# Graph attention loop: the row multiply of an item at the end of its own step on VectorE

**Profiler page.** One profiled execution on the slowest core, in us unless ns is written; L12 is line 12 of the kernel. 1 busy time (PEld: TensorE's weight loads), 2 busy tenths in 40 slices (PEclk: granted clock), 3 DMA queues, 4 the chain that ended last, 5 costly groups with the idle time before them and its releaser, 6 DMA issues. The chain is left out here.

```text
span 1191.0 us, 29930 instructions
## 1 busy us (share of the span) xinstructions
PE 951.1 (80%) x8264; PEld 806.3 (68%) x8265; DVE 828.1 (70%) x1841; ACT 655.8 (55%) x1828; POOL 657.9 (55%) x627
## 2 busy tenths in 40 slices
PE   5818888898777777767769999771599999999993
PEld 3507777677565655545558899771498998998882
DVE  5548787676777767787889888749788555555551
ACT  4526767677576755645556666432386445444541
POOL 2057777777677776776780000000588777776631
PEclk9859999999889988998889999755699999999997
DMA  5445555555555565654400000372374323322324
GB/s 162 146 118 157 157 159 152 161 161 159 148 152 147 158 193 145 195 145 135 111 2 1 1 0 1 133 255 106 134 224 118 55 50 50 46 45 44 46 33 122
DMA packets 77003, 134.72 MB, mean 113 GB/s; under 512 B 15266, under 2 KB 47212, under 8 KB 76704
## 3 DMA queue, kind: packets, MB, share of 16 engines
q0 software_dynamic: 31360, 67.73, 23.8%
q1 hardware_dynamic: 43104, 62.92, 16.5%
q10 hardware_dynamic: 2416, 2.62, 0.7%
HBM read 114.94 MB, written 21.49 MB: 115 GB/s over the span
## 5 line engine op out<-in xcount | busy, mean ns | idle before, releaser
L736 POOL DMA_INDIRECT rows<-table,src_i x384 | 374.0, 974 | 140.0 <-issue 111.9
L1106 PE MATMUL ps_sum<-wx,sel 128*128 128x264 f32 x976 | 270.2, 424 | 84.1 <-DVE wx L810 83.6
L1106 PEld LDWEIGHTS ps_sum<-wx,sel 128*128 128x128 f32 x976 | 189.9, 205 | 132.2 <-DVE wx L810 101.7
L984 ACT ACTIVATE sel<-iota_n,dst_e 128x128 f32 x488 | 155.7, 392 | 188.7 <-PE ps_sum L1106 168.5
L810 DVE TENSOR_TENSOR wx<-rows,ps_am 128x1024 f32<-128x1024 f32 x122 | 148.4, 1217 | 43.1 <-ACT ps_am L993 40.8
L1297 ACT ACTIVATE e_hf<-e_ps_h,e_b 128x256 f32<-128x256 f32 (+1 forms) x256 | 93.3, 446 | 135.0 <-PE e_ps_h L1244 134.7
L1244 PE MATMUL e_ps_h<-e_xh,w 128*128 128x256 bf16 (+1 forms) x1024 | 153.8, 264 | 3.2 <-DVE e_xl L1324 3.0
L1258 PE MATMUL e_ps_y<-w,e_hh 128*128 x896 | 148.5, 273 | 0.5 <-issue 0.2
L1937 POOL DMA_INDIRECT sums<-e_y,dest_i x56 | 98.6, 1760 | 65.9 <-DVE e_y L2006 52.3
L209 POOL DMA_INDIRECT xin_rows<-tokens,token_i x56 | 74.8, 1335 | 96.7 <-DVE token_i L1835 77.1
L1258 PE MATMUL e_ps_y<-w,e_hl 128*128 x448 | 122.1, 273 | 0.0
(11 more groups left out here) (403 smaller groups left out, 1923.3 us busy)
## 6 DMA issues: line engine op xcount, KB each, us to landing
dst_all<-dst_f SPq DMA_DIRECT2D x98, 256.0 KB, 3.4
acc<-in_L_ffn_W_dram SPq DMA_DIRECT2D x12, 1024.0 KB, 5.5
rows<-table,src_i POOLq DMA_INDIRECT x392
w<-in_L_ffn_W_dram SPq DMA_DIRECT2D x4, 1024.0 KB, 11.4
tokens<-w SPq DMA_DIRECT2D x5, 640.0 KB, 9.1
sums<-acc SPq DMA_DIRECT2D x1, 3200.0 KB, 15.2
table<-agg SPq DMA_DIRECT2D x4, 660.0 KB, 4.3
acc<-in_x_dram SPq DMA_DIRECT2D x4, 640.0 KB, 9.1
```

The lines of the kernel that those rows point to most:

```text
L736: nc.gpsimd.indirect_dma_start(rows[:, slot, j, :], None, k.table, bass.IndirectOffsetOnAxis(ap=k.src_i[:, j, g:g + 1], axis=0)).then_inc( ...
L984: m = nc.scalar.activation(sel[:, i % RING, j, :], k.iota_n[:, bass.ds(b * P, P)], ACT.Abs, scale=-1.0, bias=k.dst_e[:, j, bass.ds(g, 1)])
L1106: m = nc.tensor.matmul(ps_sum[i % 2][:], sel[:, s, j, :], wx[:, s, j, :], start=(j == 0), stop=(j == JG - 1))
```

**Old kernel.**

- time, median of 3: 1199.55 us (1199.35 to 1200.07)
- profiled execution: time, span: 1192.73 us, 1191.0 us
- TensorE busy: 951.1 us (80%)
- VectorE busy: 828.1 us (70%)
- ScalarE busy: 655.8 us (55%)
- GpSimd busy: 657.9 us (55%)
- graph loop: first multiply, last add: 87.5 us, 597.97 us
- mean granted TensorE clock: 0.907

**Reference program.**

```python
h = (xn @ W).reshape(N, HEADS, HEAD_DIM)
a_src = jnp.einsum('nhd,hd->nh', h, att_src)
a_dst = jnp.einsum('nhd,hd->nh', h, att_dst)
e = jax.nn.leaky_relu(a_src[src] + a_dst[dst], NEG_SLOPE)
emax = jax.ops.segment_max(e, dst, num_segments=N)
ee = jnp.exp(e - emax[dst])
denom = jax.ops.segment_sum(ee, dst, num_segments=N)
alpha = ee / denom[dst]
msg = h[src] * alpha[:, :, None]
agg = jax.ops.segment_sum(msg, dst, num_segments=N)
...
x = x + gnn(xn) + mix(xn)
x = x + ffn(_layernorm(x, axis=-1))
```

**Patch.** In `step(i)` of VectorE the multiply of item i-1, behind the logits of item i, goes; the multiply of item i stands at the end of the step. The one multiply that stood behind the loop goes as well. The other engines' lists and all buffers stay as they are.

```diff
                 logits(i)
                 if i < TILES:
                     self_loops(i)
-                if i >= 1:
-                    weigh(i - 1)
                 if i >= 2:
                     add(i - 2)
                 if i + 2 < ITEMS:
...
                 behind(i)
                 if i >= FINISH_AT:
                     finish(i - FINISH_AT)
+                weigh(i)
...
             for i in range(ITEMS):
                 step(i)
-            weigh(ITEMS - 1)
             add(ITEMS - 2)
             add(ITEMS - 1)
```

**Forecast.** The issue of row gathers on GpSimd was taken to bound the graph loop. Earlier slots (9 us) and the tail (3 us) gave 12 us, of which 11 were kept: 1188.5 us, from 1181 to 1198.

**Outcome.** Run time stayed within half a per cent, up by 0.42%.

The changed kernel takes 1207.16 us (median of 20 runs, 1199.19 to 1211.27), the kernel before 1201.33 us (20 runs, 1194.11 to 1209.40). The ratio is 1.0042, with a 95% interval of 1.0023 to 1.0061: it is slower, by about 5 us, where 1188.5 us and a gain were forecast.

The account below looks back on a forecast made before the run.

Parts of the forecast that it names:

- The loop is bound by the issue of gathers on GpSimd: Graph loop: 384 row gathers need about 489 us whatever the other engines do; some 20 us are lost on the way.
- The change removes no work: VectorE's step: the change only frees each ring slot about one step earlier, some 4 us more slack at each hiccup.
- GpSimd's pace of 5.1 us a group leaves VectorE idle: VectorE in the loop: given as a reason why a costly meeting of multiply and exp was unlikely.
- A slot freed a step earlier: GpSimd's waits for the four-deep row ring: 8 to 10 of 14.8 us real loss (23.2 us of waits) come back.
- The tail: Loop's end: the last but one sum is done before the last item's rows arrive, taking off about 3 us.
- The strongest way to slower: VectorE's multiply meets ScalarE's exp sooner; 0.2 us more for 122 items gives about 1205 us; slower by over 0.2%: 0.11.

**Why the prediction was wrong.**

Forecast were 1188.5 us (1181 to 1198) and a gain; measured were 1207.16 us and 0.42% slower. The main cause is work that no busy row shows. To address its operands, VectorE's selection of item i+2 (`select_t`) needs seven or eight register operations of VectorE's sequencer (0.39 us an item), and every fourth item also a load of a word (0.5 us). In the kernel before they ran while the 1.21 us multiply in front of the add and the selection was busy. The change took the multiply from there, and left only the 0.43 us add to hide them: VectorE's unexplained idle before the selection rose from 5.5 to 51.0 us, of which 27 us came out of another wait at the same place. With most of this work done a step earlier, right behind the multiply, and every tensor instruction in its place, the changed kernel took 1190.91 us, 0.9908 (0.9877 to 0.9939) of the kernel before. The uncovered address work thus cost about 16 us (1207.16 - 1190.91), more than the gain that the change has in it.

- The loop is bound by the issue of gathers on GpSimd, 489 us for 384, with some 20 us lost. Right as a floor: the gathers kept their length (974 and 975 ns) and their gaps. What came on top went with GpSimd's waits for a free slot of the row ring (ring waits): 19.4 us of waits at 1190.91 us (the addresses done behind the multiply), 31.1 us in the changed kernel at 1207.16 us, 55.6 us at 1231.75 us (the changed kernel with the word of block numbers loaded for every item).
- "The change removes no work", and GpSimd's pace of 5.1 us a group leaves VectorE idle. This is the step that failed. No work was removed, but the sum took from it that VectorE's step keeps its length, and put nothing in for work that a moved instruction had been hiding. Idle with the releaser "issue", 0.3 us or more, now stood in front of the selection in 100 of 122 items, and it reached the ring: in the two traces the last gather started at 591.9 us against 585.9 us, 6 us later, where 8 to 10 us earlier was forecast. The profile before held the clue, as idle before the selection with the releaser "issue" in only 15 of 122 items, though its registers are computed anew for each.
- A slot freed a step earlier gives 8 to 10 of the 23.2 us of ring waits back. Not in the change as it stands, where they rose to 31.1 us. The mechanism is there once the address work is covered: with the addresses done behind the multiply in both orders, the old order took 1202.45 us with 29.9 us of ring waits and the new one 1190.91 us with 19.4 us, 10.5 us less waiting and 11.5 us less time (14 us by the ratios 1.0026 and 0.9908). Against the kernel before itself the ring waits fell by 3.8 us only. So the time of 1190.91 us, near the forecast, is no proof of its sum.
- The tail gives 3 us. Wrong. From the start of the last gather to the last add it took 12.1 us before, 14.5 us after, and 13.0 us with the addresses covered. Five small operations of the side work stand in front of the multiply of the third last item and hold it, so three sums run back to back (24 matmuls, 7.49 us) where two did (16, 6.09 us). These operations took 2.8 us in the changed kernel and 1.1 us in the kernel before; in the changed one they ran beside tensor operations of GpSimd, which goes with the stretch but is not shown to cause it. The sum had looked only at the last two items.
- The strongest way to slower: the multiply meets the exp too soon, about 1205 us. The time was close by chance, the mechanism was not this one. The waits for the exp fell from 40.8 to 34.3 us, and in the fastest variant, 1190.91 us, they were 54.1 us. Nor does its sum come out: against a gain of 12 us, 122 items need 0.1 us each to eat it and not 0.15 us, and 0.2 us each would give about 1212 us. Moving the side work from between logits and multiply brought the exp nearer and gave 1196.36 us instead of 1190.91 us with the addresses covered, but the two intervals overlap.

The change also puts the multiply behind the side work. That late multiplies caused the loss is not borne out either: with the multiply ahead of the side work the changed kernel took 1209.32 us, 1.0075 (1.0049 to 1.0101) of the kernel before. And with the addresses covered the multiply is as late in the list as in the changed kernel, and the loss is gone.

The strongest evidence beside that is a pair in which VectorE loads the word of block numbers for every item and not for every fourth, 92 loads more. In the changed kernel they cost 25 us (1231.75 us), in the kernel before nothing that could be told from noise (1203.13 us, 1.0012 with an interval of 0.9984 to 1.0039). The same instructions cost next to nothing behind a long operation, and much behind a short one.

What stays open is how the 16 us divide between the word loads and the register operations; no run took away one of them alone.

**What to carry to other kernels.**

Before moving a long operation, look at what follows it in the same engine's list: register operations, loads of words and unpacked addresses of later instructions run in its shadow, and no busy time shows them. When an operation that takes its operands' places from registers loses its long predecessor, put its address work behind the long operation's new place in the same edit; here that turned 0.4% slower into 0.9% faster. Where the work is hidden already, the same edit gave nothing (1.0026). A rise of idle with the releaser "issue", a few tenths of a us in nearly every pass of a loop, is the sign to look for, and rows of the engine's queue (DVEq) price it.

**What the runs showed of the hardware.**

A register operation of VectorE's sequencer before the selection took 36 to 80 ns in the median, and the load of a word into a register 314 ns, followed by 190 ns of unpacking (load, unpacking and an assertion of 23 ns: 0.53 us). Uncovered, an item without a load showed 0.34 us of idle before the selection and one with a load 0.9 us, in most items.

The Trainium skill (DMA: Bandwidth & Descriptors, section Latency and other measured facts) gives a floor of about 600 ns for such a `tensor_load`; the instruction is shorter here, 314 ns, and what it cost an item, 0.56 us of idle, lies near that figure. The measured figures are the ones used here.

The cost of moving one short operation can be far above its own length: the 0.49 us selection placed behind VectorE's side work closed a ring over TensorE's list and made the kernel 11% slower (1.1063).

Five small VectorE operations on 128 x 25 elements took 0.18 to 0.21 us each while GpSimd issued gathers (kernel before), and 0.20 to 0.77 us each while GpSimd ran tensor operations (changed kernel). That GpSimd's operations stretch them is likely but not shown.
